# Input weights re-laid by transfer and two of them issued by ScalarE; first token tiles normalised by VectorE and GpSimd together, without a shift

## The chip, the cores and the metric

One Trainium2 chip, one program on its eight cores. The metric is the device time of the slowest core in microseconds, lower being better. The cores share nothing during the run: cores 0 to 3 work on the first sequence of the batch and cores 4 to 7 on the second, each core on its own quarter of the tokens.

## The reference

The layer is a bidirectional Mamba-2 block behind and before layer norms, with a small quantised feed-forward matrix at the end. Only its start matters here:

```python
x: (2, 2048, 256) fp32
xn = (x - mean(x)) / sqrt(var(x) + 1e-5)          # per token, over 256 channels
zxbcdt = xn @ W_in.T                              # W_in: (1288, 256): z 512, xBC 768, dt 8
z, xBC, dt = split(zxbcdt)
xBC = silu(depthwise_causal_conv(xBC, conv_w, conv_b))   # 4 taps
# state-space scan in chunks of 128 tokens, forward and reversed, gate by silu(z),
# rms norm, @ W_out.T, sum of both ways, layer norm, fp6-quantised x, @ W_ffn + bias
```

Everything is fp32. Where the products with W_in and the normalised tokens are made, both operands are split into a high part (rounded to the fast fp32 format) and a low part, and three products high x high, low x high and high x low are added.

## The kernel before, in words

Each core needs the tokens of its own quarter (512 tokens, "own") and, to know the state that enters it, those of the three other quarters ("light" sets 0, 1, 2). Tokens come in tiles of 128 x 256 fp32. A set is normalised in groups of tiles; set 0 is cut into two groups of two tiles (0,0), (0,1) and (0,2), (0,3), the other sets are one group each of four tiles (the own one of five, the fifth being six halo tokens).

A group goes through these steps, in this order, with the names of the code:

- `statistics` (VectorE): `bn_stats` of each tile (L913) and `bn_aggr` (L917), which leave mean and variance in `mv`.
- `group_rstd` (GpSimd): adds the epsilon (L1442, into `vs`) and raises to the power -0.5 (L1447, into `rstd`).
- `group_shift` (VectorE): `shift = -mean * rstd` (L924).
- `normalise` (GpSimd): `x * rstd + shift`, tile by tile, in place (L1453).
- `turn_xn` (TensorE): four transposes of 128 x 128 for two tiles (L622), into one PSUM bank.
- `take_hi` (ScalarE, L1254) and `take_lo` (VectorE, L936): the high and the low part, into `xnh` and `xnl`.

The input weights land in `wi`, part of the space that is called `space_o`. `weight_high` (ScalarE, L1240) makes the high part `wih` of one cut of columns, `weight_low` (VectorE L897 for the first two cuts, GpSimd L1421 for the others) the low part `wil`. The cuts are, in columns of 128: x channels 0 and 1; x channels 2 and 3; B and C; z; dt.

`project_x` (TensorE, L596) makes one 128-channel row block of the projection of a set, six products. For set 0 it is cut: `project_half` makes the first 256 tokens, from the first two tiles, and `project_x` the other 256. `take_x` (ScalarE, L1281) copies the block out of PSUM, `center` (ScalarE, L1311) scales it by the central tap and adds the bias, in PSUM, and then `tap1`, `tap2` (VectorE, L1028), `tap0_mul` (ScalarE, L1325) and `tap0_add` (GpSimd, L1491) add the other taps. There are 21 such blocks over all sets. After them come the light states, the scan of the own tokens in eight chunk steps, and a tail of quantising and output.

`keep_warm` is three matmuls of zeros of 128 x 512 (L589), and there are 19 more of them ahead of everything (L872).

The order on each engine is written out by hand in the table `ORDER`, one list of step names for an engine; the n-th time that a name stands in a list does its n-th piece of work. Each engine runs its list in order, and semaphores hold a step back until what it needs is there. All transfers are issued by SyncE in this order: tokens of tiles (0,0), (0,1); the identity (64 KB); weights of cut 0 (256 KB); tiles (0,2), (0,3) (256 KB); weights of cuts 1 and 2 (512 KB); the constants; set 1; the halo; weights of z; weights of dt; the own tokens; and behind the second `turn_xn`, set 2 and the rest.

## Time and profile before

| What | us |
|---|---|
| Median of 3 runs | 161.54 |
| Lowest and highest | 161.13, 161.87 |
| The profiled execution's own time | 160.66 |
| Its span on the slowest core, core 0 | 158.9 |
| Spans of the eight cores | 156.5 to 158.9 |

| Engine, core 0 | Busy us | Share of the span |
|---|---|---|
| TensorE | 142.6 | 90% |
| VectorE | 125.3 | 79% |
| ScalarE | 106.5 | 67% |
| GpSimd | 97.6 | 61% |

The page's strip of 40 slices of the span (about 4 us each) shows TensorE well below full only in the first six and the last two or three slices, and the transfers near full in slices 2 to 6. The profile's times are of one execution of 160.66 us; its spans begin at the first instruction and end with the last, and 1.76 us of the execution's time lie outside the slowest span.

### The profile page before, as it was taken

The numbers are of one execution on the slowest core, as the hardware profiler recorded it, in microseconds if no ns is written. First come the engines' busy times: TensorE is split into PE (matmuls) and PEld (weight loads), VectorE is DVE, ScalarE is ACT, GpSimd is POOL, SyncE is SP. The second block draws the span as 40 slices with busy tenths as digits, with TensorE's granted clock in tenths as the row PEclk, the third lists the DMA queues.
The fourth block names the chain that finished last, engine by engine and source line by source line (L and its number), as shares of the span: only waits on it lengthen the run. The fifth ranks groups of instructions, "written<-read, shape, count | busy, mean of one in ns | idle before, by whom it ended". The sixth has DMA issues, their size and how long they took to land.

```text
span 158.9 us, 2734 instructions; the slowest of 8 cores (156.5 to 158.9 us)
## 1 busy us (share of the span) xinstructions
PE 142.6 (90%) x807; PEld 104.5 (66%) x811; DVE 125.3 (79%) x270; ACT 106.5 (67%) x171; POOL 97.6 (61%) x125
## 2 busy tenths in 40 slices
PE   7938979798989979999899999999999999999662
PEld 2418966566778756874576677876877887987431
DVE  0264489898999998944868999997586577999981
ACT  3132699899999999998979993349993642141130
POOL 2543489999953300529475179779599877367350
PEclk9996999999999999999999999999999999999999
DMA  4998950000000000000000000000000000000012
GB/s 90 213 298 280 294 214 0 2 4 4 0 0 4 0 2 0 0 0 0 4 0 0 0 0 4 0 2 2 4 0 0 0 4 0 0 2 0 2 38 98
DMA packets 3263, 6.23 MB, mean 39 GB/s; under 512 B 560, under 2 KB 1584, under 8 KB 3248
## 3 DMA queue, kind: packets, MB, share of 16 engines
q1 hardware_dynamic: 3248, 6.04, 12.8%
q8 instruction: 7, 0.11, 0.3%
q14 instruction: 8, 0.07, 0.1%
HBM read 5.52 MB, written 0.52 MB: 38 GB/s over the span
## 4 chain that ended last, share of the span: by engine, by line
PE 47%; DVE 19%; issue 18%; POOL 13%; DVEq 0%; ACT 0%; POOLq 0%
PE bank L810 8%; PE bank L734 7%; PE bank L596 5%; POOL space_x L1453 4%; PE bank L786 4%; DVE bank L1028 4%; PE bank L794 3%; PE bank L725 3%; POOL rstd L1447 3%; POOL space_b L1491 2%; PE bank L759 2%; PE bank L773 2%; PE bank L768 2%; PE bank L776 2%; PE bank L802 2%
## 5 line engine op out<-in xcount | busy, mean ns | idle before, releaser
L1491 POOL TENSOR_TENSOR space_o<-space_o,tap 128x512 f32<-128x512 f32 x11 | 14.1, 1287 | 17.8 <-ACT tap L1325 16.0
L596 PE MATMUL bank<-xnh,wih 128*128 128x512 f32 (+1 forms) x50 | 19.9, 397 | 2.1 <-DVE space_o L1028 1.2
L596 PE MATMUL bank<-xnh,wil 128*128 128x512 f32 (+1 forms) x50 | 18.4, 369 | 0.0
L596 PE MATMUL bank<-xnl,wih 128*128 128x512 f32 (+1 forms) x50 | 18.4, 369 | 0.0
L1311 ACT ACTIVATE bank<-bank,cb 128x512 f32<-128x512 f32 x21 | 15.6, 750 | 0.3
L810 PEld LDWEIGHTS bank<-space_x,space_a 128*128 128x128 f32 x128 | 15.1, 192 | 0.5 <-issue 0.5
L810 PE MATMUL bank<-space_x,space_a 128*128 128x64 f32 x128 | 15.2, 272 | 0.0
L1028 DVE SCALAR_TENSOR_TENSOR bank<-space_a,cb,bank 128x512 f32<-128x512 f32 x18 | 13.2, 738 | 2.5 <-ACT bank L1311 2.5
L596 PEld LDWEIGHTS bank<-xnh,wih 128*128 128x128 f32 x50 | 10.1, 202 | 5.5 <-issue 4.3
L1491 POOL TENSOR_TENSOR space_b<-space_b,tap 128x512 f32<-128x512 f32 x8 | 10.3, 1289 | 5.2 <-ACT tap L1325 5.2
L1057 DVE TENSOR_TENSOR space_x<-bank,wl 128x512 f32<-128x512 f32 x12 | 8.0, 687 | 6.3 <-PE bank L734 3.3
L1511 POOL TENSOR_TENSOR space_a<-space_a,sz 128x512 f32<-128x512 f32 x8 | 10.6, 1328 | 3.4 <-DVE space_a L1101 3.4
L1028 DVE SCALAR_TENSOR_TENSOR space_o<-rawo,cb,space_o 128x512 f32<-128x512 f32 x15 | 12.0, 824 | 0.6 <-POOL space_o L1483 0.3
L1366 ACT ACTIVATE space_a<-bank 128x512 f32<-128x512 f32 x16 | 8.9, 591 | 4.8 <-PE bank L776 4.8
L734 PE MATMUL bank<-space_x,btl 128*128 128x512 f32 x24 | 11.6, 599 | 0.1
L1082 DVE SCALAR_TENSOR_TENSOR space_a<-space_a,bank 128x1024 f32<-128x1024 f32 x8 | 9.7, 1212 | 1.7 <-ACT space_a L1366 1.7
L596 PEld LDWEIGHTS bank<-xnl,wih 128*128 128x128 f32 x50 | 10.0, 199 | 1.5
L1281 ACT ACTIVATE space_a<-bank 128x512 f32<-128x512 f32 x15 | 8.8, 595 | 3.1 <-PE bank L596 2.8
L596 PEld LDWEIGHTS bank<-xnh,wil 128*128 128x128 f32 x50 | 10.0, 200 | 1.0
L1498 POOL TENSOR_TENSOR space_x<-space_x,coef 128x512 f32<-128x512 f32 x6 | 7.0, 1165 | 4.4 <-DVE space_x L1075 4.2
L1372 ACT ACTIVATE space_n<-space_a 128x512 f32<-128x512 f32 x8 | 5.0, 627 | 5.7 <-POOL space_a L1511 5.7
L1453 POOL TENSOR_SCALAR space_x<-space_x,rstd,shift 128x256 f32<-128x256 f32 x12 | 7.0, 594 | 2.8 <-DVE shift L924 2.8
(214 smaller groups left out, 404.3 us busy)
## 6 DMA issues: line engine op xcount, KB each, us to landing
space_o<-w_in_t SPq DMA_DIRECT2D x2, 512.0 KB, 8.3
space_x<-x_light SPq DMA_DIRECT2D x2, 512.0 KB, 7.7
cb<-cblock SPq DMA_DIRECT2D x1, 640.0 KB, 8.3
space_x<-x_light SPq DMA_DIRECT2D x2, 256.0 KB, 4.5
xo<-x_own SPq DMA_DIRECT2D x1, 512.0 KB, 10.6
wo<-w_out_t SPq DMA_DIRECT2D x1, 512.0 KB, 7.4
out<-space_a SPq DMA_DIRECT2D x4, 128.0 KB, 1.7
cb<-cblock SPq DMA_DIRECT2D x1, 454.0 KB, 8.3
```

What stands on the lines that cost most here:

```text
L596: done = pe.matmul(place, left[a](kk), right[b](kk), start=(at == 0), stop=(at == len(pairs) - 1))
L734: pe.matmul(state_bank[:], btl[:, s % 2, t, :], xd[:, i % 2, :], start=(t == 0), stop=(t == Q - 1)).then_inc(light_done, 1)
L810: last = pe.matmul(yd_bank[:, h * HD:(h + 1) * HD], ee[:, n % 2, h * P:(h + 1) * P], xd[:, n % 2, h * HD:(h + 1) * HD], start=False, stop= ...
L1028: v.scalar_tensor_tensor(sum_out(k, which), raw_of(k, shift_of(k, which)), tap_weight(k, which), sum_in(k), ALU.mult, ALU.add).then_inc(do ...
L1057: v.tensor_tensor(heads(xd[:, i % 2, :]), heads(x_bank(i)[:]), over_heads(wl[:, i * HEADS:(i + 1) * HEADS]), ALU.mult).then_inc(lx_taken, 1)
L1082: v.scalar_tensor_tensor(heads(ee[:, n % 2, :], P), heads(ee[:, n % 2, :], P), 1.0, g_bank[:, cols].unsqueeze(1).to_broadcast([P, HEADS, P ...
L1281: a.activation(to, proj_bank(k)[:], ACT.Copy).then_inc(x_taken, 1)
L1311: a.activation(proj_bank(k)[:], proj_bank(k)[:], ACT.Identity, scale=tap_weight(k, PAD), bias=c("conv_b", k, 1)).then_inc(act_center_made, 1)
L1366: a.activation(ee[:, n % 2, half * DI:(half + 1) * DI], e_bank(half)[:], ACT.Exp).then_inc(e_taken, 1)
L1453: g_.tensor_scalar(normed(g, t), tile_of(g, t), rstd[:, t:t + 1], shift[:, t:t + 1], ALU.mult, ALU.add).then_inc(xn_ready, 1)
L1491: g_.tensor_tensor(conv_of(k), conv_of(k), tap[:, i % 2, :], ALU.add).then_inc(pool_conv_done, 1)
L1511: g_.tensor_tensor(yy[:, n % 2, :], yy[:, n % 2, :], sz[:, chunk(n), :], ALU.mult).then_inc(gated, 1)
```

## The change

The weights `w_in_t` are stored on the host piece by piece, so that what one transfer brings lies in one run for each partition: the rows of a transfer are 2 KB, 4 KB and 4.16 KB where they were 1 KB, 2 KB and 2 KB, and the 8 dt columns (256 runs of 32 bytes) come with the z columns. The row of `w_in_t` and that of `cblock` are padded to a multiple of 256 bytes. The first two weight transfers are issued by ScalarE ahead of its first step. The shift is gone: a tile is normalised as `(x - mean) * rstd`. The epsilon is added by VectorE instead of GpSimd, and of the tiles (0,0), (0,2), (1,0), (1,2) VectorE makes the normalisation, GpSimd that of all others. All four lists of `ORDER` are written anew.

```diff
+W_PIECES = ((XC, XC + 2 * P), (XC + 2 * P, DC), (ZC, XC), (DC, NPROJ))
+ON_DVE = {(0, 0), (0, 2), (1, 0), (1, 2)}
...
     "tensor": """
-        turn_xn keep_warm keep_warm turn_xn project_half project_half project_x project_x project_half
+        turn_xn turn_xn keep_warm project_half project_x project_half project_x project_half project_half
...
+LATE_AT = -(-EARLY // 64) * 64
+CB_ROW = LATE_AT + -(-(NCB - EARLY) // 64) * 64
+W_ROW = -(-KD * NPROJ // 64) * 64
...
+        def piece_at(n):
+            return sum(KD * (hi - lo) for lo, hi in W_PIECES[:n])
+
+        def raw_weights(lo, hi):
+
+            n, (first, end) = next((n, one) for n, one in enumerate(W_PIECES) if one[0] <= lo and hi <= one[1])
+            flat = wi[:, piece_at(n):piece_at(n + 1)]
+            return flat.rearrange("p (k c) -> p k c", k=KD)[:, :, lo - first:hi - first]
...
+        def normed_up_to(eng, g, t):
+
+            tiles = [(s, u) for s in range(PARTS) for u in range(TILES[s]) if (s, u) < (g, t)]
+            need(eng, dve_normed, sum(one in ON_DVE for one in tiles))
+            need(eng, xn_ready, sum(one not in ON_DVE for one in tiles))
...
             sy.dma_start(xl[:, 0, 0:Q // 2], x_light[:, 0, 0:Q // 2]).then_inc(head_loaded, 16)
             sy.dma_start(cb[:, 0:P], cblock[:, 0:P]).then_inc(ident_loaded, 16)
-            lo, hi = W_CUTS[0]
-            sy.dma_start(wi[:, :, lo:hi], w_in_t[:, :, lo:hi]).then_inc(wi_loaded[0], 16)
             sy.dma_start(xl[:, 0, Q // 2:], x_light[:, 0, Q // 2:]).then_inc(light_loaded[0], 16)
-            sy.dma_start(wi[:, :, hi:DC], w_in_t[:, :, hi:DC]).then_inc(wi_loaded[1], 16)
             sy.dma_start(cb[:, P:EARLY], cblock[:, P:EARLY]).then_inc(cb_loaded, 16)
             sy.dma_start(xl[:, 1], x_light[:, 1]).then_inc(light_loaded[1], 16)
             sy.dma_start(xh[:], x_halo).then_inc(halo_loaded, 16)
-            sy.dma_start(wi[:, :, ZC:XC], w_in_t[:, :, ZC:XC]).then_inc(wi_loaded[2], 16)
-            sy.dma_start(wi[:, :, DC:], w_in_t[:, :, DC:]).then_inc(wi_loaded[2], 16)
+            sy.dma_start(wi[:, piece_at(2):], w_in_t[:, piece_at(2):KD * NPROJ]).then_inc(wi_loaded[2], 16)
...
                     v.bn_aggr(mv[:, t, :], stats[:, t, :]).then_inc(mean_made, 1)
-
-            def group_shift(i):
-                g, tiles = GROUPS[i]
                 cols = slice(tiles[0], tiles[-1] + 1)
-                dve.wait_ge(rstd_made, i + 1)
-                need(dve, xn_ready, tiles_before(g))
-                v.scalar_tensor_tensor(shift[:, cols], mv[:, cols, 0:1].rearrange("p t o -> p (t o)"), -1.0, rstd[:, cols],
-                                       ALU.mult, ALU.mult).then_inc(shift_made, 1)
+                dve.wait_ge(mean_made, before + tiles[-1] + 1)
+                v.tensor_scalar(vs[:, cols], mv[:, cols, 1:2].rearrange("p t o -> p (t o)"), EPS, None,
+                                ALU.add).then_inc(var_made, 1)
+
+            def dve_normalise(i):
+                g, t = sorted(ON_DVE)[i]
+                dve.wait_ge(rstd_made, group_of(g, t) + 1)
+                v.tensor_scalar(normed(g, t), tile_of(g, t), mv[:, t, 0:1], rstd[:, t:t + 1],
+                                ALU.subtract, ALU.mult).then_inc(dve_normed, 1)
...
+            a.dma_start(wi[:, 0:piece_at(1)], w_in_t[:, 0:piece_at(1)]).then_inc(wi_loaded[0], 16)
+            a.dma_start(wi[:, piece_at(1):piece_at(2)], w_in_t[:, piece_at(1):piece_at(2)]).then_inc(wi_loaded[1], 16)
             for step, i in steps(ORDER["scalar"]):
                 does[step](i)
...
             def normalise(i):
                 g, tiles = GROUPS[i]
-                pool.wait_ge(shift_made, i + 1)
+                pool.wait_ge(rstd_made, i + 1)
                 for t in tiles:
-                    g_.tensor_scalar(normed(g, t), tile_of(g, t), rstd[:, t:t + 1], shift[:, t:t + 1],
-                                     ALU.mult, ALU.add).then_inc(xn_ready, 1)
+                    if (g, t) not in ON_DVE:
+                        g_.tensor_scalar(normed(g, t), tile_of(g, t), mv[:, t, 0:1], rstd[:, t:t + 1],
+                                         ALU.subtract, ALU.mult).then_inc(xn_ready, 1)
```

Where the lists differ at the start of the program is best seen in the instructions themselves. VectorE, from its first instruction on tokens; of before, then of the change (`vs` is variance plus epsilon, `wil` the low part of weights, `xnl` that of tokens):

```order
L913 BN_STATS stats<-space_x 128x6 x2
L917 BN_AGGR mv<-stats 128x2 x2
L924 SCALAR_TENSOR_TENSOR shift<-mv,rstd 128x2
L897 TENSOR_TENSOR wil<-space_o,wih 128x2x256
L913 BN_STATS stats<-space_x 128x6 x2
L917 BN_AGGR mv<-stats 128x2 x2
L924 SCALAR_TENSOR_TENSOR shift<-mv,rstd 128x2
L936 TENSOR_TENSOR xnl<-bank,xnh 128x2x256
L897 TENSOR_TENSOR wil<-space_o,wih 128x2x256
L936 TENSOR_TENSOR xnl<-bank,xnh 128x2x256
L913 BN_STATS stats<-space_x 128x6 x4
```

```order
L932 BN_STATS stats<-space_x 128x6 x2
L936 BN_AGGR mv<-stats 128x2 x2
L939 TENSOR_SCALAR vs<-mv 128x2
L945 TENSOR_SCALAR space_x<-space_x,mv,rstd 128x256
L932 BN_STATS stats<-space_x 128x6 x2
L936 BN_AGGR mv<-stats 128x2 x2
L939 TENSOR_SCALAR vs<-mv 128x2
L945 TENSOR_SCALAR space_x<-space_x,mv,rstd 128x256
L916 TENSOR_TENSOR wil<-space_o,wih 128x2x256
L957 TENSOR_TENSOR xnl<-bank,xnh 128x2x256 x2
L916 TENSOR_TENSOR wil<-space_o,wih 128x2x256
L932 BN_STATS stats<-space_x 128x6 x4
```

The first low part of weights stood between the statistics of the two groups of set 0 and stands behind the second group's normalisation now; both low parts of tokens follow it. TensorE, from its first instruction, with the numbers of the banks (bank 2 holds channel block 0 of set 0, bank 3 block 1; the first three products of a half are those of channel rows 0 to 127); of before, then of the change:

```order
L872 MATMUL bank7<-idle 128x512 x19
L622 MATMUL bank0<-cb,space_x 128x128 x4
L589 MATMUL bank7<-idle 128x512 x6
L622 MATMUL bank1<-cb,space_x 128x128 x4
L596 MATMUL bank2<-xnh,wih 128x256
L596 MATMUL bank2<-xnh,wil 128x256
```

```order
L891 MATMUL bank7<-idle 128x512 x19
L641 MATMUL bank0<-cb,space_x 128x128 x4
L641 MATMUL bank1<-cb,space_x 128x128 x4
L608 MATMUL bank7<-idle 128x512 x3
L615 MATMUL bank2<-xnh,wih 128x256
L615 MATMUL bank2<-xnh,wil 128x256
```

The six matmuls of zeros between the two turns are gone, and three stand behind the second turn, ahead of the first product. Behind these rows, before: half of block 0, half of block 1, the rest of block 0, the rest of block 1. Now: half of block 0, the rest of block 0, half of block 1, the rest of block 1. ScalarE, from its first instruction; of before, then of the change:

```order
L1240 ACT_TABLE_LOAD
L1240 ACTIVATE wih<-space_o 128x2x256
L1254 ACTIVATE xnh<-bank 128x2x256
L1240 ACTIVATE wih<-space_o 128x2x256
L1254 ACTIVATE xnh<-bank 128x2x256
L1240 ACTIVATE wih<-space_o 128x2x256
L1281 ACTIVATE space_a<-bank 128x512
```

```order
L1422 DMA space_o<-w_in_t 128x512
L1423 DMA space_o<-w_in_t 128x1024
L1261 ACT_TABLE_LOAD
L1261 ACTIVATE wih<-space_o 128x2x256
L1275 ACTIVATE xnh<-bank 128x2x256 x2
L1261 ACTIVATE wih<-space_o 128x2x256 x2
L1302 ACTIVATE space_a<-bank 128x512
```

Two transfers stand ahead of ScalarE's table load, and the high parts of the second and third cuts of weights stand behind both high parts of tokens.

## Rows read from the trace of the kernel before

**Rows 1.** Spans and granted TensorE clock of three of the eight cores.

```profile
core 0: 158.9 us, clock 0.989
...
core 3: 156.5 us, clock 1.000
core 4: 158.2 us, clock 1.000
```

**Rows 2.** Busy time by stage, core 0: TensorE, weight load, VectorE, ScalarE, GpSimd, clock, transfers.

```profile
17.00:62.00 45.00, 39.98 (x205) 30.61 (x206) 41.57 (x101) 43.29 (x69) 28.72 (x33) 1.00 0.12 39
62.00:134.00 72.00, 71.20 (x450) 51.68 (x450) 56.74 (x86) 53.02 (x83) 50.70 (x54) 1.00 0.00 1
```

**Rows 3.** Instructions in time order, core 0, start and duration in us.

```profile
3.94 0.75 DVE L913 BATCH_NORM_STATS2 stats<-space_x 128x6 f32<-128x256 f32 x2 [2.81 <-DMA space_x<-x_light]
...
6.33 1.09 POOL L1453 TENSOR_SCALAR space_x<-space_x,rstd,shift 128x256 f32<-128x256 f32 x2 [0.30 <-DVE shift L924]
...
7.61 0.60 PE L622 MATMUL bank<-cb,space_x 128*128 128x128 f32 x4
...
8.05 1.46 PE L589 MATMUL bank<-idle 128*128 128x512 bf16 x6
...
8.65 0.75 DVE L913 BATCH_NORM_STATS2 stats<-space_x 128x6 f32<-128x256 f32 x2
...
9.70 0.23 POOL L1442 TENSOR_SCALAR vs<-mv 128x2 f32<-128x2 f32 x1 [2.27 <-DVE mv L917]
10.01 0.73 POOL L1447 TENSOR_TENSOR rstd<-vs,mhalf 128x2 f32<-128x2 f32 x1
...
11.04 1.52 POOL L1453 TENSOR_SCALAR space_x<-space_x,rstd,shift 128x256 f32<-128x256 f32 x2 [0.30 <-DVE shift L924]
...
12.71 1.07 PE L622 MATMUL bank<-cb,space_x 128*128 128x128 f32 x4 [3.20 <-POOL space_x L1453]
...
17.06 0.60 ACT L1281 ACTIVATE space_a<-bank 128x512 f32<-128x512 f32 x1 [2.13 <-PE bank L596]
...
20.00 1.43 ACT L1311 ACTIVATE bank<-bank,cb 128x512 f32<-128x512 f32 x2
```

**Rows 4.** The same view of core 3.

```profile
11.49 0.63 PE L622 MATMUL bank<-cb,space_x 128*128 128x128 f32 x4 [1.36 <-POOL space_x L1453]
...
17.55 1.43 ACT L1311 ACTIVATE bank<-bank,cb 128x512 f32<-128x512 f32 x2
```

**Rows 5.** The same view of core 4.

```profile
8.75 0.75 DVE L913 BATCH_NORM_STATS2 stats<-space_x 128x6 f32<-128x256 f32 x2
...
12.81 0.63 PE L622 MATMUL bank<-cb,space_x 128*128 128x128 f32 x4 [3.41 <-POOL space_x L1453]
...
15.93 0.60 ACT L1281 ACTIVATE space_a<-bank 128x512 f32<-128x512 f32 x1 [1.34 <-PE bank L596]
...
18.86 1.43 ACT L1311 ACTIVATE bank<-bank,cb 128x512 f32<-128x512 f32 x2
```

**Rows 6.** Stages of core 0 again; the last three columns are clock, transfer share, GB/s.

```profile
0.00:3.00 3.00, 1.82 (x5) 0.72 (x6) 0.27 (x1) 1.28 (x1) 1.04 (x9) 1.00 0.31 86
3.00:6.00 3.00, 3.00 (x9) 1.05 (x8) 0.97 (x4) 0.00 (x0) 0.92 (x2) 1.00 0.89 126
6.00:10.00 4.00, 3.51 (x19) 1.57 (x16) 1.73 (x6) 1.23 (x2) 1.35 (x4) 1.00 1.01 292
...
12.00:15.00 3.00, 2.29 (x11) 2.32 (x12) 0.69 (x2) 1.11 (x2) 0.56 (x1) 0.62 0.85 275
```

**Rows 7.** Transfer issued at 2.30 us (tiles (0,2), (0,3)): KB, us to landing.

```profile
space_x<-x_light SPq DMA_DIRECT2D x1, 256.0 KB, 5.8
```

**Rows 8.** One line's instructions: ns least, median, most (GpSimd normalising one tile).

```profile
L1453 POOL TENSOR_SCALAR space_x<-space_x,rstd,shift x12: 554/558/986, 6.3 to 31.8; 128x256 f32<-128x256 f32 x12
```

**Rows 9.** VectorE in time order: the nearest rows to its new instructions.

```profile
28.18 0.16 DVE L1203 TENSOR_SCALAR wscl<-wmax 128x16 f32<-128x16 f32 x1
...
34.86 0.41 DVE L1207 TENSOR_SCALAR space_o<-space_o 128x512 int32<-128x512 int32 x1
```

144 lines of the change are left out of this document (74 added, 70 removed).

## The prediction

> **What bounds the kernel now.** I read the spans by core first, then the stages, then the first 20 us in order of time, on several cores. The spans differ by 2.4 us though all cores do the same work: 158.9 us on core 0, 156.5 on core 3 [rows 1]. The stages say why a difference can survive: from 17 to 62 us ScalarE is busy for 43.3 of 45 us and VectorE for 41.6, and from 62 to 134 us TensorE for 71.2 of 72 [rows 2]. So from 17 us on some engine is always full, and what is late at 17 us should be late at the end. The traces of three cores test that. The second central tap (the pair of L1311) starts at 20.00 us on core 0, 17.55 on core 3, 18.86 on core 4 [rows 3, 4, 5]; taken from the spans [rows 1] this leaves 138.9, 138.95 and 139.3 us. The rest of the program takes 139 us whenever it starts. The kernel is bound by its start, one for one, and then by a full chain that the change touches only in its order.
>
> The start, on core 0 [rows 3]. The first two token tiles land at 3.94 us, are normalised at 7.42 and turned at 7.61, but that is not what TensorE's first product waits for: behind this turn stands the second, which waits 3.2 us for the tiles of the second group. Their statistics start at 8.65 us and they are normalised at 12.56, 3.91 us later. Then come the turn at 12.71, three projection pieces, and ScalarE's first copy (`take_x`) at 17.06, after 2.13 us of waiting. On this core the clock also fell: 0.62 granted over 12 to 15 us [rows 6], that is, mostly the lower level of 1.2 GHz, after TensorE had stood still for 3.2 us. On core 4, which stood still for 3.41 us and has clock 1.000, statistics at 8.75 lead to `take_x` at 15.93: 7.18 us against core 0's 8.41 [rows 1, 3, 5]. The fall costs 1.23 us there.
>
> **The change part by part**, on core 0, the slowest of the profile.
>
> *When the second group's statistics can start.* They need their tiles. These were issued at 2.30 us and landed 5.8 us later, at 8.1 [rows 7]; VectorE came at 8.65, after the first weight low part, which no longer stands in front. SyncE now issues them third instead of fourth, earlier by one issue, but the two weight transfers (0.26 and 0.52 MB) start on ScalarE's queue at the same moment as the first tokens. No row shows two queues at once, so I bound it. If the two share equally, the 0.59 MB of SyncE's first three transfers are through when 1.18 MB have moved. Rows 6 give 0.26 MB by 3 us, 0.38 MB more by 6, then 0.29 MB per us: 1.18 MB at 7.9 us [rows 6]. The last byte of these tiles before (0.85 MB, 6.7 us by the same count) was followed by 1.4 us until landing: so 9.3 us. But 3 to 6 us, at 126 GB/s, is the slow spell in which the 1 KB weight pieces travelled; if 2 KB pieces go at 290 from 3 us on, it is 3 + 0.92/0.29 + 1.4 = 7.6. I take 7.9, near the fast end, because the spell's pieces are the ones that are doubled. If the tokens go first whatever ScalarE issues, they land at 6.5 or so and VectorE's own chain of the first group decides, at about 7. The first group itself is late by this sharing: 0.26 MB more ahead of its end, 0.9 us at 290 GB/s and up to 2 at 126; its chain, 3.48 us from 3.94 to 7.42, is shortened to 2.5 by what is worked out below for the second, so its turn is at about 8.1 us instead of 7.61, and nothing waits for that, because the second turn is far behind.
>
> The Trainium skill (DMA: Bandwidth & Descriptors, Issuing engines are not separate DMA queues) says that transfers of several engines run on the same 16 and interleave, and that issuing from several engines saves only the sequencers' issue time. By that rule the equal share above is the right case and the gain from a second issuer is one issue time; no run here shows it yet.
>
> *Statistics to normalised, 3.91 us.* The epsilon moves to VectorE: GpSimd's 0.23 us and one hop go, a VectorE instruction as the small one of rows 9 (0.16) comes: -0.2 us. The shift and its two hops go: from the end of L1447 at 10.74 to 11.04 [rows 3]: -0.3 us. GpSimd makes one tile instead of two: 1.52 us becomes 0.56 alone or 0.99 beside a working VectorE [rows 8]: -0.5 to -1.0, I take -0.7. VectorE's tile lies beside it; its price lies between 0.16 (16 wide) and 0.41 (512 wide) [rows 9], about 0.29 for 256. Sum -1.2, so 2.7 us.
>
> *Normalised to `take_x`.* On core 4, at full clock, 3.12 us from the turn at 12.81 to 15.93: the turn 0.63, three pieces of 0.7, 0.4 of hops [rows 5]. Now two pieces are enough, since block 0 is completed before block 1 begins: -0.7. Three matmuls of zeros stand in front: half of the six in 1.46 us [rows 3], +0.73. So 3.15 us. The weight parts fit beside it: the first low part runs on VectorE right behind its tile, during turn and zeros, and the second cut's low part is wanted only at the fourth piece.
>
> So at full clock `take_x` is at 7.9 + 2.7 + 0.1 + 3.15 = 13.8 us instead of 17.06.
>
> *The clock.* TensorE now has no zeros between the turns. It ends the first turn at about 8.7 and starts the second at 10.7: 2.0 us idle. Core 3 idled 1.36 us and kept the clock, core 0 idled 3.2 and lost it [rows 3, 4], core 4 idled 3.41 and kept it [rows 5]. So it is open. The time is the slowest of eight cores, so one fall counts. I take a fall on the slowest core at the price of before, 1.23 us, and 0.1 more as more pieces lie in it: `take_x` at 15.1. That is 1.95 us earlier.
>
> *After that.* Four VectorE tiles are added, two of them (set 1) inside the full stretch, 2 x 0.29; five shifts of 0.16 leave and five epsilons of 0.16 come, nothing. VectorE has 3.4 us free in 17 to 62 us [rows 2], ScalarE sets the pace there, so the 0.58 costs between 0 and 0.58: I take 0.2. GpSimd loses five epsilon instructions and four tiles, 3.4 us, cover only, since it is free for 16 us of that stretch; worth nothing to 0.5. The new lists keep the same work; what their order is worth I cannot read from a trace and put at plus or minus 0.8 us. ScalarE's two issues come before its table load and are over long before the first weights land: nothing.
>
> Sum: 1.95 - 0.2 = 1.75 us, in a profiled execution of 160.66 us: 158.9. Its own time is 0.88 us below the median of the runs, and the same gain from the median, 161.54, gives 159.8 us.
>
> **The rivals.**
>
> *The clock stays up on all cores.* For: the idle time shrinks from 3.2 to 2.0 us. Against: 2.0 us lies between core 3's 1.36, which kept it, and core 0's 3.2, which did not, and eight cores have to keep it. Then `take_x` is at 13.8, gain 3.25 - 0.2 = 3.05: 158.5 us.
>
> *The second group's tokens come no earlier.* By the slow end above they land at 9.3 us. Then `take_x` is at 9.3 + 5.95 + 1.33 = 16.6, gain 0.45 - 0.2: 161.3, no change. For it: the bytes are the same, and 0.79 MB of weights that were behind or between the tokens now run beside them. This is the case in which moving the issue does nothing.
>
> *Slower: the weights' queue is served ahead of the tokens'.* If the 0.79 MB of ScalarE go first, the first tokens end after 1.05 MB, at 7.4 us, and land 1.4 later at 8.8; their chain of 2.5 us ends at 11.3, and the second group's statistics, behind VectorE's tile in its list, start then. `take_x` is at 11.3 + 5.95 + 1.33 = 18.6, +1.5 and +0.2: 163.2. It decides from statistics at about 9.6 us upward (17.06 less 7.28 less 0.2), where the earlier start is used up. Against: the first tokens are issued at the same moment as the weights.
>
> The skill's rule on interleaving, above, speaks for the second of these and against the third.
>
> **How the numbers follow.** Clock falls on the slowest core, 159.8: 0.42. Stays up, 158.5: 0.28. Tokens no earlier, 161.3: 0.16. Served behind the weights, 163.2: 0.10. Something in the new order, either way: 0.04. The range of 158.0 to 161.4 takes the first three and half a microsecond of the order's share below, and leaves out the fourth. A measurement of this kernel tells about 0.5% from no change, 0.8 us. Below 160.7: the first two and a little of the rest, 0.72; within: 0.16; above 162.35: 0.12.
>
> **What would show it.** In the new trace of the slowest core: the second statistics at about 7.9 us (7 to 9.3 decides between my cases); 2.7 us from there to the second turn, without a shift; one GpSimd tile of 0.6 to 1.0 us; `take_x` at 13.8 or 15.1, with the granted clock of 11 to 15 us telling which; and 139 us from the second central tap to the end, more or less what the new order is worth. The prediction is wrong if the first tokens land after 6 us and hold VectorE up, if that 139 moves by over 1 us, or if cores with an early `take_x` do not end early.

## The result, and the profile after

The changed kernel took 183.53 us (median of 4 runs, 183.23 to 183.93) against 161.33 us (160.78 to 161.87, 4 runs) for the kernel before beside it: ratio 1.139, 95% interval 1.132 to 1.146. The forecast of 159.8 us missed by 24 us, with the sign wrong. In this kernel pairs of neighbouring cores can fall to a granted clock of 0.81 for the rest of a run, some 15 us later at the end; all four runs of the changed kernel had such pairs and none of the four of before, while further on both kernels show them and also do without, so the ratios of the experiments are between runs in which no pair fell.

Start with the spans of the eight cores in the profiled run of 183.93 us.

```profile
core 0: 164.0 us, clock 0.979
core 1: 166.7 us, clock 0.969
core 2: 180.7 us, clock 0.819
core 3: 180.9 us, clock 0.819
core 4: 166.2 us, clock 0.969
core 5: 165.5 us, clock 0.969
core 6: 181.3 us, clock 0.812
core 7: 182.1 us, clock 0.811
```

Two things lie on top of each other. Even the four cores that keep their clock end at 164.0 to 166.7 us, each 5 to 9 us later than the same core of before (158.0 to 158.9 us). The other four end 15 us later still. They have to be explained apart.

**The start.** The same view as [rows 3], core 0 of the changed kernel, start and duration in us:

```profile
4.18 0.75 DVE L932 BATCH_NORM_STATS2 stats<-space_x 128x6 f32<-128x256 f32 x2 [3.06 <-DMA space_x<-x_light]
...
7.77 0.63 PE L641 MATMUL bank<-cb,space_x 128*128 128x128 f32 x4
...
9.02 0.75 DVE L932 BATCH_NORM_STATS2 stats<-space_x 128x6 f32<-128x256 f32 x2 [2.42 <-DMA space_x<-x_light]
...
10.28 0.74 POOL L1466 TENSOR_TENSOR rstd<-vs,mhalf 128x2 f32<-128x2 f32 x1 [2.65 <-DVE vs L939]
11.05 0.41 DVE L945 TENSOR_SCALAR space_x<-space_x,mv,rstd 128x256 f32<-128x256 f32 x1 [0.86 <-POOL rstd L1466]
11.13 1.88 POOL L1473 TENSOR_SCALAR space_x<-space_x,mv,rstd 128x256 f32<-128x256 f32 x1
...
13.15 1.09 PE L641 MATMUL bank<-cb,space_x 128*128 128x128 f32 x4 [4.75 <-POOL space_x L1473]
...
17.35 0.60 ACT L1302 ACTIVATE space_a<-bank 128x512 f32<-128x512 f32 x1 [1.44 <-PE bank L615]
```

And core 7, the slowest:

```profile
5.60 0.75 DVE L932 BATCH_NORM_STATS2 stats<-space_x 128x6 f32<-128x256 f32 x2 [4.48 <-DMA space_x<-x_light]
...
10.55 0.75 DVE L932 BATCH_NORM_STATS2 stats<-space_x 128x6 f32<-128x256 f32 x2 [2.53 <-DMA space_x<-x_light]
...
14.68 1.09 PE L641 MATMUL bank<-cb,space_x 128*128 128x128 f32 x4 [4.86 <-POOL space_x L1473]
...
19.58 0.60 ACT L1302 ACTIVATE space_a<-bank 128x512 f32<-128x512 f32 x1 [2.15 <-PE bank L615]
```

VectorE waits for tokens now, before both groups. The first tokens come at 4.18 us on core 0 and 5.60 on core 7, those of the second group at 9.02 and 10.55, against 3.94 and 8.65 on core 0 before [rows 3]. GpSimd's single tile takes 1.88 us beside VectorE, more than its two tiles did (1.52). The transfers say why the tokens are late; the stage from 3 to 6 us as in [rows 6], then ScalarE's two issues with KB and us to landing, core 0:

```profile
3.00:6.00 3.00, 3.00 (x9) 1.04 (x8) 1.14 (x5) 0.63 (x2) 0.57 (x1) 1.00 1.04 283
```

```profile
space_o<-w_in_t ACTq DMA_DIRECT2D x1, 512.0 KB, 6.5
...
space_o<-w_in_t ACTq DMA_DIRECT2D x1, 256.0 KB, 3.7
```

The slow spell of 126 GB/s [rows 6] is gone on this core, 283 now, as the longer pieces had made me hope; on core 7 the same stretch has 184. But 512 KB of weights take 6.5 us, while the second group's 256 KB of tokens, issued at 1.6 us, need 7.4: the weights got more than their equal share. Why they did stays open. The second turn, meant for 10.7 us, starts at 13.15 and 14.68, TensorE stands still for 4.8 us instead of the 2.0 I worked out, and the clock falls behind it on both: 0.64 over 12 to 15 us on core 0, 0.50 over 16 to 18 us on core 7. `take_x` is at 17.35 and 19.58 us; 17.06 was before.

GpSimd's normalising instruction over the whole of core 0, ns least, median, most (before: [rows 8]):

```profile
L1473 POOL TENSOR_SCALAR space_x<-space_x,mv,rstd x8: 1222/1230/1882, 6.3 to 31.6; 128x256 f32<-128x256 f32 x8
```

**The middle.** From the first `take_x` to the end of its core, before took 158.9 - 17.06 = 141.8 us on core 0. Now core 0 takes 164.0 - 17.35 = 146.7, and core 4, 166.2 - 19.50, the same. So 4.9 us are lost behind the start on cores whose clock stays up. The own tokens show where; the changed kernel, then before, core 0, same columns:

```profile
37.76 5.22 POOL L1473 TENSOR_SCALAR space_n<-xo,mv,rstd 128x256 f32<-128x256 f32 x4
...
40.45 1.09 PE L641 MATMUL bank<-cb,space_n 128*128 128x128 f32 x4 [3.62 <-POOL space_n L1473]
```

```profile
36.64 2.71 POOL L1453 TENSOR_SCALAR space_n<-xo,rstd,shift 128x256 f32<-128x256 f32 x4 [0.31 <-DVE shift L924]
...
37.94 0.63 PE L622 MATMUL bank<-cb,space_n 128*128 128x128 f32 x4 [0.23 <-issue]
```

The four own tiles cost GpSimd 5.22 us instead of 2.71, and TensorE waits 3.62 us for the first two. The stages of core 0 (columns as in [rows 2]) show what follows:

```profile
36.00:40.00 4.00, 0.83 (x4) 0.34 (x2) 4.00 (x7) 3.97 (x5) 3.90 (x4) 1.00 0.00 0
40.00:44.00 4.00, 3.55 (x13) 3.00 (x14) 2.94 (x10) 1.33 (x3) 4.00 (x4) 0.57 0.00 0
...
17.00:62.00 45.00, 36.97 (x192) 28.72 (x192) 40.56 (x98) 38.37 (x64) 34.81 (x29) 0.96 0.09 36
62.00:134.00 72.00, 70.81 (x435) 50.85 (x436) 58.38 (x92) 56.78 (x85) 48.14 (x50) 1.00 0.01 1
```

TensorE is busy for 0.83 of 4 us, and its clock then falls a second time (0.57 over 40 to 44 us). In the stretch of 17 to 62 us ScalarE, which was full before with 43.3 of 45 us [rows 2], is busy for 38.4: 4.9 us more of free time in the engine that had set the pace. It is as much as is lost behind the start; that the two are one and the same is likely and not shown by this row alone.

**The clock of 0.81.** The same view on core 7:

```profile
22.00:23.00 1.00, 0.97 (x9) 0.77 (x7) 0.99 (x2) 1.00 (x3) 1.00 (x1) 0.98 1.02 425
23.00:24.00 1.00, 0.58 (x5) 0.59 (x6) 0.97 (x2) 0.90 (x1) 1.00 (x2) 0.81 0.35 143
...
62.00:134.00 72.00, 71.06 (x365) 51.02 (x364) 53.73 (x88) 53.42 (x77) 38.52 (x39) 0.81 0.00 1
```

From 23 us on the granted clock is 0.81, neither the half nor the full level. Apart from a fall between 32 and 38 us, down to 0.50, it stays there; from 62 to 134 us TensorE is busy for 71 of 72 us and makes 365 matmuls in the time of 435 on core 0 or 450 before. The Trainium skill (TensorE: Matmul & The Clock Gate, Part 1) names a limiter that holds a whole die at 13/16 of the clock while the load lasts. The figure agrees with 0.81; the extent does not: cores 2 and 3 fell and 0 and 1, of the same die and as busy, did not. It comes in pairs here, and the measurement decides.

### The profile page after: what moved, and what is told of

Same layout as the page of the kernel before. It is cut to its first block, busy times and chain, and to the rows that moved or that the text cites. A ratio compares the mean times of both kernels' runs of the same rounds, so it can differ in the third digit from the quotient of the medians.

```text
span 182.1 us, 2736 instructions; the slowest of 8 cores (164.0 to 182.1 us)
## 1 busy us (share of the span) xinstructions
PE 164.7 (90%) x811; PEld 122.3 (67%) x811; DVE 132.6 (73%) x274; ACT 106.7 (59%) x171; POOL 104.3 (57%) x116
## 4 chain that ended last, share of the span: by engine, by line
PE 66%; POOL 10%; DVE 8%; issue 7%; DMA 5%; ACT 1%; SPq 0%; DVEq 0%; POOLq 0%; ACTq 0%
PE bank L615 11%; PE bank L829 9%; PE bank L753 7%; DMA space_x<-x_light 5%; PE bank L805 5%; POOL space_x L1473 4%; PE bank L813 4%; PE bank L857 4%; PE bank L744 3%; POOL space_n L1473 3%; PE bank L876 2%; PE bank L787 2%; PE bank L821 2%; PE bank L778 2%; PE bank L795 2%
## 5 line engine op out<-in xcount | busy, mean ns | idle before, releaser
L615 PE MATMUL bank<-xnh,wih 128*128 128x512 f32 (+1 forms) x50 | 21.7, 434 | 2.5 <-issue 1.6
L829 PEld LDWEIGHTS bank<-space_x,space_a 128*128 128x128 f32 x128 | 18.3, 223 | 3.6 <-issue 3.3
L615 PE MATMUL bank<-xnh,wil 128*128 128x512 f32 (+1 forms) x50 | 20.2, 403 | 0.0
L615 PE MATMUL bank<-xnl,wih 128*128 128x512 f32 (+1 forms) x50 | 20.0, 399 | 0.0
L829 PE MATMUL bank<-space_x,space_a 128*128 128x64 f32 x128 | 18.0, 303 | 0.0
L1078 DVE TENSOR_TENSOR space_x<-bank,wl 128x512 f32<-128x512 f32 x12 | 8.2, 690 | 10.5 <-PE bank L753 7.2
L615 PEld LDWEIGHTS bank<-xnh,wih 128*128 128x128 f32 x50 | 11.4, 229 | 5.5 <-issue 4.4
L753 PE MATMUL bank<-space_x,btl 128*128 128x512 f32 x24 | 14.2, 703 | 0.0
L615 PEld LDWEIGHTS bank<-xnl,wih 128*128 128x128 f32 x50 | 11.3, 226 | 1.6
L641 PE MATMUL bank<-cb,space_x 128*128 128x128 f32 x24 | 4.9, 342 | 7.0 <-POOL space_x L1473 6.4
L1275 ACT ACTIVATE xnh<-bank 128x512 fp32r<-128x512 f32 x8 | 4.8, 596 | 10.3 <-PE bank L641 9.3
```

What stands on the lines that cost most here:

```text
L615: done = pe.matmul(place, left[a](kk), right[b](kk), start=(at == 0), stop=(at == len(pairs) - 1))
L753: pe.matmul(state_bank[:], btl[:, s % 2, t, :], xd[:, i % 2, :], start=(t == 0), stop=(t == Q - 1)).then_inc(light_done, 1)
L829: last = pe.matmul(yd_bank[:, h * HD:(h + 1) * HD], ee[:, n % 2, h * P:(h + 1) * P], xd[:, n % 2, h * HD:(h + 1) * HD], start=False, stop= ...
```

## The experiments

My theory after reading this trace: GpSimd's subtract and multiply is slow and is paid at full clock, twice (in the start and in the middle); the second issuer is the smaller price; the clock of 0.81 is a third matter. Rivals: the issuer alone did it, or the new lists.

### Parts taken back, and done alone

**GpSimd multiplies and adds**, all else changed (this kernel adds the plain mean, so its values are off, at the same work):

```diff
-                        g_.tensor_scalar(normed(g, t), tile_of(g, t), mv[:, t, 0:1], rstd[:, t:t + 1],
-                                         ALU.subtract, ALU.mult).then_inc(xn_ready, 1)
+                        g_.tensor_scalar(normed(g, t), tile_of(g, t), rstd[:, t:t + 1], mv[:, t, 0:1],
+                                         ALU.mult, ALU.add).then_inc(xn_ready, 1)
```

> The changed kernel, with GpSimd's normalisation written as x * rstd + mean (multiply, add) in place of (x - mean) * rstd (subtract, multiply); its values differ a little from the reference's, the work and its operands are the same. Theory A (the pair of operations costs GpSimd 1.23 us a tile where multiply and add cost 0.55, and this is what delays the tokens): the tile takes 0.55 to 1.0 us, the second turn on core 0 comes at about 12.2 us instead of 13.15, and the idle spells of TensorE at 28 to 42 us go; cores at full clock end at 159 to 162 us instead of 164 to 167. Theory B (the late landing of the tokens alone is the cause): tile times fall but the spans stay within 1 us of 164 to 167. On the lower clock of 0.81: if it follows from the stalls that the slow tiles make, it is gone and the slowest core is at 160 to 162; if it has another cause, some cores stay at 0.81 and end at 176 to 181.

Measured: median 164.31 us; runs without a low pair 164.0 to 164.3, ratio to before 1.018 (1.015 to 1.020); two of five runs, with cores 6 and 7 at the low clock, 179.1 and 179.3. The tile is back at 0.56 us, core 0:

```profile
L1473 POOL TENSOR_SCALAR space_n<-xo,rstd,mv x4: 555/556/560, 36.1 to 37.7; 128x256 f32<-128x256 f32 x4
```

The clock of 0.81 did not go with the slow tiles.

**Only the form changed, in the kernel before:**

```diff
-                    g_.tensor_scalar(normed(g, t), tile_of(g, t), rstd[:, t:t + 1], shift[:, t:t + 1],
-                                     ALU.mult, ALU.add).then_inc(xn_ready, 1)
+                    g_.tensor_scalar(normed(g, t), tile_of(g, t), mv[:, t, 0:1], rstd[:, t:t + 1],
+                                     ALU.subtract, ALU.mult).then_inc(xn_ready, 1)
```

> The kernel before, with GpSimd's normalisation as (x - mean) * rstd; shift is still computed and waited for, the order is unchanged. Theory A (price of the pair of operations): a tile takes 1.23 us instead of 0.55, the second turn is 1.3 us later, the third set's and the own tiles 2.7 and 3.3 us later, and the kernel is slower by 1.3 to 6 us on cores at full clock. Theory B: no more than 1 us slower. If these stalls bring on the clock of 0.81, some cores show it and the time is over 175 us; otherwise all cores keep 0.98 to 1.0.

Measured: 173.36 us, ratio 1.074 (1.071 to 1.077), no low pair. This one line costs 12 us, twice the upper end of what I had expected. Core 0 of this run:

```profile
42.40 5.45 POOL L1453 TENSOR_SCALAR space_n<-xo,mv,rstd 128x256 f32<-128x256 f32 x4 [0.30 <-DVE shift L924]
...
45.55 1.09 PE L622 MATMUL bank<-cb,space_n 128*128 128x128 f32 x4 [2.41 <-issue]
```

```profile
40.00:44.00 4.00, 2.11 (x9) 1.08 (x7) 3.23 (x7) 3.76 (x3) 3.61 (x5) 1.00 0.01 2
44.00:52.00 8.00, 6.45 (x29) 5.46 (x30) 5.57 (x10) 4.14 (x9) 8.00 (x7) 0.79 0.00 1
```

The same picture as in the changed kernel: late tiles, an idle TensorE, a clock that falls behind it.

**SyncE issues the weights**, all else changed:

```diff
+            sy.dma_start(wi[:, 0:piece_at(1)], w_in_t[:, 0:piece_at(1)]).then_inc(wi_loaded[0], 16)
...
-            a.dma_start(wi[:, 0:piece_at(1)], w_in_t[:, 0:piece_at(1)]).then_inc(wi_loaded[0], 16)
```

(and the second transfer likewise)

> The changed kernel, with the two early weight transfers given back to SyncE in the places they had before; layout, order and normalisation stay as changed. Theory A (two queues share the transfer engines, so the tokens land later): the first tokens land by 3.9 us on all cores instead of 4.1 to 6.9, the second pair at 6.5 to 8 instead of 9 to 10.5, and the start is 1.5 to 2.5 us earlier. Theory B (landing depends on bytes only): within 0.5 us. The clock of 0.81: if the crowded start causes it, gone (165 us or less); if not, it stays and the time is 180 to 183.

Measured: 166.1 to 166.4 us in three runs, ratio 1.031 (1.028 to 1.033); 180.3 to 181.1 in the three others, which had a low pair. The tokens come early again. Core 0:

```profile
3.93 0.75 DVE L934 BATCH_NORM_STATS2 stats<-space_x 128x6 f32<-128x256 f32 x2 [2.81 <-DMA space_x<-x_light]
...
8.46 0.75 DVE L934 BATCH_NORM_STATS2 stats<-space_x 128x6 f32<-128x256 f32 x2 [2.12 <-DMA space_x<-x_light]
```

Over the eight cores the second statistics start at 6.5 to 8.5 us, 7.8 on average, against 8.9 to 10.8, 9.8 on average, in the changed kernel, and 8.1 on average before.

**Layout and ScalarE's issue alone, in the kernel before** (transfers and layout as in the change's diff):

> The kernel before with the weights laid out by transfer and their two early transfers issued by ScalarE, nothing else. Theory A: the first tokens land up to 3 us later, the second pair 1 to 2 us later, and the kernel is 0.5 to 2 us slower. Theory B (the forecast's main case): the second pair lands no later and the kernel is the same or up to 1 us faster. If the queues cause the clock of 0.81, some cores show it and the time is over 175 us.

Measured: 162.54 us, ratio 1.008 (1.006 to 1.011), no low pair. The second statistics start at 9.0 to 10.5 us here, 9.7 on average, 1.7 us later than before. With the same layout and SyncE as the issuer they came no later than before (above), so it is the second issuer that delays the awaited tokens.

**Both taken back**, the form (again with the plain mean) and the issuer:

> The changed kernel with two of its parts taken back: SyncE issues the two weight transfers again, and GpSimd normalises its tiles by a multiply and an add (it computes x * rstd + mean here, another value at the same work). What is left of the change: the layout of the weights, VectorE's four tiles, no shift, the new lists. Theory A (two additive prices, the form of GpSimd's operation and the second issuer): the form was worth 3 to 5 us at full clock and the issuer 1 to 3, so that this kernel ends at 158 to 160.5 us on the cores that keep the clock, a little faster than before (161.3). Rival B (the new lists themselves cost 1 to 3 us in the middle, and the issuer nothing): 162 to 164. Rival C: the granted clock of 0.81 comes with VectorE normalising or with the lists and shows here too, on some runs, which are then at 177 to 181; if it comes with late tokens or with GpSimd's slow tiles, no run shows it.

Measured: 161.31 us, ratio 1.002 (1.000 to 1.005), no low pair in ten runs. With the changed kernel's own 168.2 us (below) the four corners, in us without a low pair, are:

| | ScalarE issues | SyncE issues |
|---|---|---|
| subtract, multiply | 168.2 | 166.3 |
| multiply, add | 164.1 | 161.3 |

The form is worth 4.1 to 5.0 us, the issuer 1.9 to 2.8, and both together are the whole 6.9 us by which the change is slower at full clock (the corners are from different chips, on which before took 161.0 to 161.3). Of the fifth run's core 0:

```profile
7.86 0.75 DVE L934 BATCH_NORM_STATS2 stats<-space_x 128x6 f32<-128x256 f32 x2 [1.32 <-DMA space_x<-x_light]
...
9.94 1.20 POOL L1473 TENSOR_SCALAR space_x<-space_x,rstd,mv 128x256 f32<-128x256 f32 x1
...
11.29 0.63 PE L643 MATMUL bank<-cb,space_x 128*128 128x128 f32 x4 [2.47 <-POOL space_x L1473]
...
14.40 0.60 ACT L1304 ACTIVATE space_a<-bank 128x512 f32<-128x512 f32 x1 [0.81 <-PE bank L617]
```

This is the start that I had forecast for the change: statistics at 7.9, `take_x` at 14.4 on a core that keeps its clock. Yet nothing is gained, against my expectation of 158 to 160.5 us: 157.3 - 14.40 = 142.9 us remain on core 0 and 159.2 - 15.33 = 143.9 on core 3, 1 to 2 us more than before (on average of the eight cores 143.7 against 142.0), and clocks of 0.979 and 0.989 on seven cores say that it still falls on them.

### What is slow in GpSimd's instruction

```diff
+                    if form == 0:
+                        one = g_.tensor_scalar(d, x, r, h, ALU.mult, ALU.add)
+                    elif form == 1:
+                        one = g_.tensor_scalar(d, x, m, r, ALU.subtract, ALU.mult)
+                    elif form == 2:
+                        one = g_.tensor_scalar(d, x, h, r, ALU.add, ALU.mult)
+                    else:
+                        one = g_.tensor_scalar(d, x, m, None, ALU.subtract)
```

> The kernel before, with GpSimd's normalising instruction written in four forms, one line each, on the twelve tiles of sets 1, 2 and the own one: multiply by rstd and add shift (as before), subtract mean and multiply by rstd (as changed), add shift and multiply by rstd, subtract mean alone. The values of the tiles change with the form. It measures which operation has the price. Theory A (the subtraction is slow on GpSimd): 1.23 us for both forms with a subtraction, 0.55 for both with an addition. Rival B (the pair multiply, add is a special fast one, any other is slow): add/multiply takes 1.2 us too and the subtraction alone about 0.6 or less. Rival C (an operand is slow, the column of mv that lies with stride 2): both with mv 1.2 us, add/multiply 0.55; B and A are told from it by add/multiply and by the single subtraction.

Measured: 166.12 us as a whole; on core 0, ns least, median, most; L1456 is form 0, L1458 form 1, L1460 form 2, L1462 form 3:

```profile
L1456 POOL TENSOR_SCALAR space_x<-space_x,rstd,shift x6: 554/558/1059, 6.1 to 30.7; 128x256 f32<-128x256 f32 x6
```

```profile
L1458 POOL TENSOR_SCALAR space_x<-space_x,mv,rstd x2: 1232/1234/1235, 18.4 to 31.2; 128x256 f32<-128x256 f32 x2
```

```profile
L1460 POOL TENSOR_SCALAR space_x<-space_x,shift,rstd x2: 553/556/559, 19.6 to 29.2; 128x256 f32<-128x256 f32 x2
```

```profile
L1462 POOL TENSOR_SCALAR space_x<-space_x,mv x2: 925/930/936, 20.2 to 29.8; 128x256 f32<-128x256 f32 x2
```

Theory A of this run stands: it is the subtraction. Add and multiply costs 0.556 us, as much as multiply and add; the pair with a subtraction 1.23, and a subtraction alone 0.93, more than either pair without one (1.23 was expected for it too). The operand `mv` has no share in it: as the added operand, in the run with multiply and add above, it costs 0.556 us a tile. VectorE's subtract and multiply is 0.41 us. So the shift can go without its price: negate the mean ahead of the power, and add.

### The zeros, and the clock of 0.81

**Six zeros put back between the turns** of the changed kernel (`turn_xn keep_warm keep_warm turn_xn`), first alone, later again:

> The changed kernel whole, with the six matmuls of zeros put back between the first two turns of TensorE (one line of its list). It tells what brings the granted clock of 0.81 from 21 us on. Theory A (it follows from TensorE standing still for 4.8 us on all cores and rising again in step): the idle time shrinks to some 3.4 us, the first half-clock stretch becomes shorter or goes on some cores, and the cores keep 0.97 or more afterwards: 165 to 168 us in most runs. Rival B (it follows from what runs from 20 us on, the order of the products and the other engines' work beside them): nothing changes, every run stays at 180 to 184.

Measured: 167.57 us in four runs, ratio 1.040 (1.038 to 1.042), no low pair. That looked like theory A of this run, by which TensorE's standing still brings the clock of 0.81, so the changed kernel was run again, on two further chips:

> The changed kernel once more, on the same chip and in the same minutes as the others of this group. It tells whether its granted clock of 0.81 from 21 us on belongs to the kernel or to the chip that it first ran on: theory A (the kernel): most runs at 180 to 184 us; rival B (the chip): 165 to 167, as the kernel with six zeros put back showed on the second chip.

Measured: 168.1, 168.2 and 168.6 us, and one run of 182.9 with cores 4 and 5 low.

> The changed kernel, more rounds. Full clock: 168.2 us (165 to 167 by span). Theory A (the stillness of TensorE of 4.8 us between its turns brings the granted clock of 0.81): it shows in at least twice the share of the runs of the kernel with six zeros put back, which is timed beside it. Rival B (chip and chance): the same share in both and in the kernel before.

> The changed kernel with six matmuls of zeros between the first two turns, as once before. 167.6 us at full clock again. Theory A: 0.81 in few runs or none. Rival B: in as many as without the zeros.

Measured: without the zeros 168.16 us, ratio 1.043 (1.040 to 1.046), no low pair in six runs; with them 168.06 over all seven runs, three of which had a low pair, and 167.65 over the other four, ratio 1.040 (1.036 to 1.044). Theory A has fallen: the zeros do not prevent the low clock. They are worth some 0.5 us, which the two intervals do not tell from nothing. Over all groups, each on one chip, runs with at least one low pair out of all runs:

| Group | Kernel before | Others |
|---|---|---|
| First comparison | 0 of 4 | changed 4 of 4 |
| 1 | 0 of 7 | multiply/add 2 of 5, SyncE 3 of 6, before with subtraction 0 of 4, before with ScalarE 0 of 4 |
| 2 | 2 of 19 | both taken back 0 of 10, zeros 0 of 4, GpSimd's forms 0 of 1, VectorE's four tiles 2 of 11 |
| 3 | 6 of 19 | changed 1 of 4, shortened 4 of 6, mended 1 of 10, mended with old lists 0 of 10 |
| 4 | 7 of 17 | changed 0 of 6, zeros 3 of 7, shortened with fewer zeros 3 of 12, changed with old lists 0 of 4 |

The changed kernel shows it in 5 of 14 runs, the kernel before in 15 of 66, and within a group the order is now this way, now that. What decides it in one run stays open. In the first comparison it was four of four against none of four, and no later group repeats that; that the change brought it there is neither shown nor excluded. What it costs is steady: 182.1 less 166.7 us within the profiled run, 15.4 us. It can come without idle time just ahead of it: core 2 of the shortened version (below) was at the full clock until 48 us, with TensorE busy nearly all the time from 44 us on:

```profile
44.00:50.00 6.00, 5.89 (x30) 4.92 (x31) 6.00 (x18) 5.94 (x10) 1.30 (x1) 0.98 0.00 0
50.00:60.00 10.00, 9.60 (x39) 6.96 (x39) 9.81 (x25) 9.59 (x13) 1.29 (x1) 0.81 0.01 2
```

### The lists, and a faster kernel

**VectorE normalises the four tiles of set 0, in the kernel before** (no shift for them, everything else as before):

```diff
+                if g == 0:
+                    for t in tiles:
+                        v.tensor_scalar(normed(g, t), tile_of(g, t), mv[:, t, 0:1], rstd[:, t:t + 1],
+                                        ALU.subtract, ALU.mult).then_inc(dve_normed, 1)
+                    return
```

> The kernel before with one idea of the change alone: VectorE normalises all four tiles of set 0 by subtract and multiply, right behind the statistics, without a shift; lists, transfers, GpSimd's multiply and add for all other tiles and the epsilon on GpSimd stay. Theory A (the start bounds the kernel one for one, and two VectorE tiles of 0.41 us replace 0.30 of hops and 1.52 of GpSimd's tiles): the second turn starts about 1 us earlier, 139 us remain behind the second central tap, 160.2 us, ratio 0.993. Rival B (the clock decides: TensorE stands still long enough that the fall moves with it, and on more cores): no change, 161.3. Rival C: the granted clock of 0.81 comes with the earlier start or with VectorE's tiles: 177 or more.

Measured: 160.28 us over all eleven runs, 160.18 over the nine without a low pair, ratio 0.995 (0.993 to 0.997).

**The shortened version** adds the negated mean, the epsilon on VectorE and three zeros:

```diff
+                v.tensor_scalar(shift[:, cols], mv[:, cols, 0:1].rearrange("p t o -> p (t o)"), -1.0, None,
+                                ALU.mult).then_inc(shift_made, 1)
...
-                    g_.tensor_scalar(normed(g, t), tile_of(g, t), rstd[:, t:t + 1], shift[:, t:t + 1],
-                                     ALU.mult, ALU.add).then_inc(xn_ready, 1)
+                    g_.tensor_scalar(normed(g, t), tile_of(g, t), shift[:, t:t + 1], rstd[:, t:t + 1],
+                                     ALU.add, ALU.mult).then_inc(xn_ready, 1)
```

> A version meant to be faster than both: the kernel before with VectorE's four tiles of set 0 (as in the run before with these alone, 160.28 us), and besides: the epsilon added by VectorE, the mean negated by VectorE right behind the statistics, beside GpSimd's power, GpSimd normalising as (x + negated mean) * rstd, an addition and a multiply at 0.556 us, so that no shift follows the power, and three more matmuls of zeros between the first two turns. Theory A (the start is paid one for one and the fall of the clock costs 1.3 us on the slowest core): 0.2 from the epsilon, 0.3 from the shift on the way of set 1, and the clock kept on most cores: 158.5 to 159.5 us. Rival B (the clock still falls on one core of eight): 159.8 to 160.3. Rival C (more zeros delay the turn on cores whose tokens come early, or the start is no longer the bound): 160.3 or more.

Measured: 158.94 and 159.15 us where no pair fell, ratio 0.987 (0.981 to 0.993); the other four runs had a low pair and took 173.8 to 175.3, so that the median of all six is 174.41. Core 0, which kept its clock, in one of these four:

```profile
8.59 2.11 PE L594 MATMUL bank<-idle 128*128 128x512 bf16 x9
...
9.62 0.73 DVE L935 TENSOR_SCALAR space_x<-space_x,mv,rstd 128x256 f32<-128x256 f32 x2 [0.81 <-POOL rstd L1456]
...
10.54 0.60 PE L627 MATMUL bank<-cb,space_x 128*128 128x128 f32 x4
...
13.64 0.60 ACT L1292 ACTIVATE space_a<-bank 128x512 f32<-128x512 f32 x1 [1.35 <-PE bank L601]
```

The zeros reach to the second turn and the clock stays up (0.995 or more on every core in the two runs without a low pair, 1.00 over 12 to 15 us on all eight cores of the profiled one), and `take_x` at 13.64 leaves 155.7 - 13.64 = 142.1 us, the remainder of before. **Without its three extra zeros:**

> The shortened version of the kernel before without its three extra matmuls of zeros: six between the first turns, as in before. With nine it was at 158.9 and 159.2 us at full clock, and at 0.81 on one pair of cores in four of six runs. Theory A (the zeros kept every core's clock up): the fall at 12 to 15 us is back on some cores, 160.0 us. Rival B (the zeros did nothing): 159.0. For the clock of 0.81: if full power from the start brings it, its share falls with the zeros; if not, it stays.

Measured: 160.63 us over all twelve runs, 160.50 over the nine without a low pair, ratio 0.997 (0.994 to 1.000). The fall is back on six of the eight cores, with clocks of 0.51 to 0.61 over 12 to 15 us, and the latest `take_x` is at 16.16 us where it was at 14.65; core 6, of 158.4 us where core 0 with a clock of 1.000 took 156.4:

```profile
12.00:15.00 3.00, 3.00 (x15) 3.00 (x15) 2.53 (x7) 1.12 (x2) 1.29 (x1) 0.51 0.97 316
```

Three matmuls of zeros are worth 1.5 us here (160.50 less 159.05, the latter from two runs on another chip; the intervals of the two ratios do not meet), and the epsilon and the negated mean nothing that shows (160.50 against 160.18 without them). **The changed kernel mended** (SyncE issues, negated mean, six zeros), with the new lists and then with the old ones:

> The changed kernel with its new lists, layout and VectorE tiles, and mended in three places: SyncE issues the two weight transfers, GpSimd adds the negated mean and multiplies (0.556 us a tile instead of 1.23), and the six matmuls of zeros stand between the first turns again. The kernel with the first two mended was at 161.3 us, level with before, though its second turn started at 11.3 us instead of 12.7 on core 0. Theory A (what the start gained there, the fall of the clock on one of eight cores took): the zeros keep the clock and it ends at 159.5 to 160.5. Rival B (the new lists are 2 us longer behind the second central tap, whatever the clock): 161 to 162. Neither shows the granted clock of 0.81.

> The changed kernel mended as before this (SyncE issues, GpSimd adds the negated mean and multiplies), but with the four lists of the kernel before: a normalisation by VectorE stands where the shifts of the first three groups stood, the other two shifts are gone. Against the mended kernel with the new lists it prices the lists. Theory A (the new lists cost 1.5 to 2.5 us behind the second central tap): 159 to 160.3 us here. Rival B (the lists are equal, VectorE's two tiles of set 1 in the full stretch and the layout cost what the start gains): 161 to 162 here too.

Measured: 161.95 us with the new lists, ratio 1.004 (1.001 to 1.007), and 160.63 with the old, ratio 0.995 (0.992 to 0.999). The second lies between its two expectations. The new lists cost 0.9%, 1.3 us. The traces put about half of it at the start: `take_x` comes at 15.4 us on average of the eight cores with the new lists and at 14.3 with the old, and the new lists have three matmuls of zeros ahead of the first product, which I had put at 0.73 us. The other half lies behind `take_x`, 144.1 us against 143.1. **The change whole, with the old lists:**

> The changed kernel whole, but with the four lists of the kernel before (VectorE's normalisations stand where the shifts of the first three groups stood). It prices the new lists with GpSimd's slow form in place. Theory A (the slow form alone cost before 12 us because its lists have TensorE wait for the tiles of set 2 and the own ones; four of its tiles are VectorE's here): 172 to 176 us at full clock, the new lists worth 4 to 7 us. Rival B (the lists are level and the two VectorE tiles of set 1 make the difference): 167 to 169.

Measured: 169.30 us, ratio 1.049 (1.044 to 1.054), between the two expectations. With the slow form in place the new lists are 1.1 us better (168.2 against 169.3, two intervals that just overlap), without it 1.3 us worse. The other 4 us between this and the 173.4 of before with the subtraction go with VectorE's four tiles, though layout and issuer differ as well; no run separates these.

## Why the prediction was wrong

By its own steps:

- **"GpSimd makes one tile instead of two: 1.52 us becomes 0.56 alone or 0.99 beside a working VectorE": this step failed, and together with the next one it carries about half of the miss at full clock, 4.1 to 5.0 of 168.2 - 159.8 = 8.4 us.** The row that priced it was of multiply and add; the change writes subtract and multiply. The tile took 1.88 us beside VectorE and 1.23 alone. Instead of -0.7 us the term is +0.36 on the way to the second turn.
- **"GpSimd loses five epsilon instructions and four tiles, 3.4 us, cover only".** It lost four tiles of 0.55 and the other thirteen grew by 0.67: for sets 2 and own alone 4.86 and 5.22 us instead of 2.17 and 2.71. The free 16 us of GpSimd were no cover, since TensorE waits for the own tiles: 3.62 us, and the clock falls behind it. Both prices of the form together are the 4.1 to 5.0 us.
- **Second statistics at 7.9 us, bounds 7.6 to 9.3.** They came between 8.86 and 10.81 on the eight cores, the slowest core at 10.55: beyond the slow bound, which had been worked out on core 0 alone (9.02). The threshold that I gave for slower, 9.6, was passed on three cores. The two queues do share, but not equally: with the rates that core 0 had (74, 283 and 257 GB/s over 0 to 3, 3 to 6 and 6 to 8 us) the equal share gives 7.8 us, and 9.02 came. The Trainium skill (DMA: Bandwidth & Descriptors, Issuing engines are not separate DMA queues) has them interleave, and the trace agrees; the step from there to equal shares was mine. The first tokens were up to 3 us late, at 4.13 to 6.88 us, after 6 us on three cores, which was one of my signs of being wrong. With SyncE as the issuer the second statistics came at 7.8 us on average. My mechanism for the slower rival was right in direction; its price is 1.9 to 2.8 us by the corners above.
- **Statistics to normalised, other terms.** Epsilon and shift together saved 0.3 us (8.65 to 11.04 before, 9.02 to 11.13 now), not 0.5; VectorE's tile is 0.41, not 0.29. Small.
- **Normalised to `take_x` 3.15 us at full clock, 1.23 more in the fall.** The fall came on all cores: 4.20 us on core 0, 4.90 on core 7. TensorE stood still for 3.1 to 4.9 us ahead of it, because the two steps above were off. How long it stands still does not decide the fall alone: in the trace of before core 6 fell after 2.45 us and core 4 did not after 3.41. That the fall is paid at about this size stands: 1.5 us between the shortened version with and without three zeros.
- **"The rest takes 139 us whenever it starts"** held as long as lists and form stayed: counted from the first `take_x`, on average of the eight cores, 142.0 us are left before and with layout and issuer alone, 142.4 with VectorE's four tiles and in the shortened version without its extra zeros. It did not hold for the change: 146.7 on cores 0 and 4. Of the 4.7 us over 142.0, 3 go with the form (143.7 without it). The rest is in the new lists, about 1 us by the two mended kernels, and in what these share besides (143.1 with the old lists), of which no run shows the parts. I had put the order at 0.8 us either way and VectorE's added tiles at 0.2.
- **The clock of 0.81** was no rival of mine, as no run of before had shown it. It is 15.3 of the 22.2 us between the medians. Nothing that these runs took away made it go, and before shows it in 15 of 66 runs, so it is no price of the change that could be forecast from these runs. On two other chips the changed kernel had it in 1 of 10 runs and before in 13 of 36. Why it hit the change in four of four first runs stays open.

The remaining 6.9 us, 168.2 against 161.3, are the change's own, and they are slower than the slow end of the range too. With form and issuer taken back the kernel is level with before and not 1.75 us faster: `take_x` came 1.2 us earlier on average of the eight cores (14.8 against 16.0), and the rest took 1.7 us longer.

## What to carry to other kernels

An instruction's duration may be taken from a row only if the operations are the same ones, not merely the engine, the shape and the name in the trace; where a change rewrites `a*b + c` as `(a - c)*b`, look for a row with that operation or bound it by the slowest row of the engine. An engine that is idle for a third of a stage still sets the end if another waits for its next tile, so ask for each lengthened instruction who waits for it before calling it covered. When a start is at the mercy of a falling clock, a few matmuls of zeros that reach to the awaited one can be worth more than a shorter chain: here 1.5 us against 0.9.

## What the runs showed of the hardware

- GpSimd, 128x256 fp32, two per-partition operands: multiply/add 0.558 us, add/multiply 0.556, subtract/multiply 1.23, subtract alone 0.93. VectorE takes 0.41 for subtract/multiply.
- A granted clock of 0.81 comes in pairs of neighbouring cores (0 and 1, 2 and 3, 4 and 5, 6 and 7), began between about 21 and 50 us in the two traces that show it, stayed to the end there, and costs 15 us of 166. Its share of runs goes from 0 of 7 to 7 of 17 for one and the same kernel, by chip.
- Two queues that start together, core 0: the weights' 512 KB landed after 6.5 us, the tokens' 256 KB after 7.4. From 3 to 6 us the eight cores moved 125 to 208 GB/s before, 186 to 221 with the new layout alone and 179 to 310 with the second queue as well; layout and second queue still cost the kernel before 1.2 us, ratio 1.008, since the bytes that came early were not the awaited ones.
